# Places of three weight tables, order of their writes, and who adds the last channel's sums, in a wavelet convolution kernel

## The chip, the cores and the metric

One core of one Trainium2 chip runs the whole kernel. The metric is the device time of one execution in microseconds (us), lower is better. Engines: TensorE (PE; its weight loads are PEld), VectorE (DVE), ScalarE (ACT), GpSimd (POOL) and SyncE (SP), which here issues every DMA.

## The reference, cut to what matters

x is (8, 96, 224, 224) in float32. x is normalised by groups of 3 channels (32 groups), goes through a depthwise wavelet convolution, and is added to the result:

```python
cur = x
for i in range(3):                       # three Haar levels
    co = haar2d(cur)                     # ll, lh, hl, hh at half size
    cur = co[:, :, 0]
    level_coeffs.append(dwconv5x5(co, wconv_w[i]) * wscale[i])
next_ll = 0
for i in reversed(range(3)):
    co = level_coeffs[i]; co[:, :, 0] += next_ll
    next_ll = ihaar2d(co)
conv = dwconv5x5(x, base_w) * base_scale + base_b + next_ll
# layer: x_out = x + conv(groupnorm(x))
```

## The kernel before, in words

**Tiling.** A channel is one period. Its 8 images in 14 strips of 16 rows lie on 112 partitions (P); a channel of X is 16 * 224 = 3584 float32 a partition (FREE), in four parts (PARTS) of 896, each with a DMA of its own. X has six places (SLOTS), channel ch in place ch % 6. The loop over the 96 channels stands, written out in order, in the program of each engine, and they meet by semaphores.

**A period.** ScalarE normalises X into XN (`normalise`, three pieces). TensorE transposes XN in seven groups (`transposes`, g = 0 to 6) into PSUM. ScalarE copies each group as float16 into XH (`high_t`), and VectorE puts the rest, PSUM less XH, into XL (`low_t`). Haar products give XH1, XL1 and XH2, XL2 for levels 1 and 2 (`high_1`, `low_1`, `high_2`, `low_2`). Then come the products with the weight tiles TW0, TW1, TW2 (`own`, `outer`, `inner`, `level_2`, `own_1`, `outer_1`), which hold the kernels of a channel spread out as band matrices. The sums of level 0 go from PSUM onto X on VectorE (`final`); those of level 1 and 2 go to N1 and N2 on ScalarE (`n1_out`, `n2_out`); GpSimd adds N2 to N1 (`n1_add`, two instructions) and N1 to X (`x_add`, two for each of four parts), and SP stores each part (`store_part`). Groups of three channels share their statistics: VectorE takes `chan_stats` (8 instructions a channel) some channels ahead, at the end of period 0 for channels 3 and 4 at once.

XH and XL have 144 columns: 8 of zeros, 112 of data, 24 of zeros (SHIFT = 8). The products read shifted windows of them, so these border columns must be clear.

**The weight tables.** At the start VectorE works out all kernels of the 96 channels on 96 partitions, into ZP (float16, padded). From ZP each table lv is spread by 32 copies of 480 elements (`spread_table`), one for each of 32 entries, into a place in SBUF, and written from there to `table[lv]` in DRAM, one row for each channel. Later `load_tw(ch)` reads a channel's rows back in eight DMAs into one of two buffers of TW0, TW1, TW2. Entries of table 0 have PX = 480 elements; those of tables 1 and 2 have PXE = 672, with 96 zeros (EDGE) on either side, since a half of the tile is read from 96 elements further on.

Table 0 is spread into EA, a tile of its own. Tables 1 and 2 are both spread into EB, which lies over the places 3 to 5 of X; so table 2 is spread only when all of table 1 has landed in DRAM, and x of channels 3 to 5 is loaded only when all tables have. Each table is written in two DMAs: the first 16 channels (FIRST, semaphore `table_first`), then the other 80 (`table_in`).

**The order at the start**, engine by engine. SP: constants, x of channels 0 to 2, the tables in the order 1, 0, 2, each as soon as it is spread, the first 16 channels and the rest together; `load_tw(0)` when the three first parts have landed; x of channels 3 to 5 when all has landed; then the loop. ScalarE: clears of ZP, of the edges in EB, of TW, of XH's and XL's border columns, of XH1 to XL2; the Haar constants; `root(0)`; `normalise(0, 0..2)`; `high_t(0, 0..6)`. VectorE: kernels, table 1, table 0, statistics of channels 0 to 2, mean and variance with TensorE; then

```python
            dve.wait_ge(table_first[1], 16)
            dve.wait_ge(table_in[1], 16)
            spread_table(2, EB)
            for g in range(NG):
                low_t(0, g).then_inc(t_low, 1)
```

GpSimd does nothing until the first `n1_add`. TensorE transposes channel 0 and, in `period(0)`, waits for the weight tile and all seven low parts before its first product.

**The end.** Behind TensorE's last product (`outer_1(C - 1)`) come `n1_out` on ScalarE, `n1_add` and `x_add` of channel 95 on GpSimd, and its four stores.

## Time and profile before

| | |
|---|---|
| median of 3 runs | 1995.1 us (1986.3 to 2005.47) |
| the profiled execution: its time | 1988.8 us |
| its span, first to last instruction | 1987.0 us |
| granted TensorE clock over the span | 0.995 |
| busy: TensorE | 1816.6 us (91%) |
| busy: VectorE | 1469.0 us (74%) |
| busy: ScalarE, GpSimd | 957.6 us (48%), 964.6 us (49%) |
| DMA | 365.92 MB, mean 184 GB/s |

The median is of executions without a profile. Every duration and time below comes from the one profiled execution; its marks are us from the start of its span. A row of a group or of a timeline names the line of the kernel, the engine, the operation and the tiles as output<-input. L622 is the helper that issues nearly all products, L450 a copy of a table's spread, L235 a table's write, L202 and L208 the loads of a weight tile, L187 a load of x, L192 a store.

### The profile page before, as it was taken

The numbers are of one execution on the slowest core, as the hardware profiler recorded it, in microseconds if no ns is written. First come the engines' busy times: TensorE is split into PE (matmuls) and PEld (weight loads), VectorE is DVE, ScalarE is ACT, GpSimd is POOL, SyncE is SP. The second block draws the span as 40 slices with busy tenths as digits, with TensorE's granted clock in tenths as the row PEclk, the third lists the DMA queues.
The fourth block names the chain that finished last, engine by engine and source line by source line (L and its number), as shares of the span: only waits on it lengthen the run. The fifth ranks groups of instructions, "written<-read, shape, count | busy, mean of one in ns | idle before, by whom it ended". The sixth has DMA issues, their size and how long they took to land.

```text
span 1987.0 us, 92763 instructions
## 1 busy us (share of the span) xinstructions
PE 1816.6 (91%) x41696; PEld 1655.8 (83%) x41696; DVE 1469.0 (74%) x2814; ACT 957.6 (48%) x1490; POOL 964.6 (49%) x964
## 2 busy tenths in 40 slices
PE   0489999999999999999999999999999999999996
PEld 0388888888888888888888888888888888888886
DVE  7387777778777877777777777787877787777763
ACT  4245454544545454545454545545454545454542
POOL 0045454645455554545454545454554545454546
PEclk9999999999999999999999999999999999999998
DMA  8756666666666666666666666666666666666633
GB/s 232 203 150 177 195 180 191 183 198 184 193 186 187 197 178 189 185 200 174 197 179 193 182 194 179 200 186 186 194 183 188 186 199 179 187 179 202 180 110 102
DMA packets 148216, 365.92 MB, mean 184 GB/s; under 512 B 24656, under 2 KB 61520, under 8 KB 147536
## 3 DMA queue, kind: packets, MB, share of 16 engines
q1 hardware_dynamic: 147824, 360.00, 63.2%
q8 instruction: 331, 5.42, 1.1%
q14 instruction: 61, 0.50, 0.1%
HBM read 194.56 MB, written 165.35 MB: 181 GB/s over the span
## 4 chain that ended last, share of the span: by engine, by line
issue 51%; POOL 49%; POOLq 0%
POOL X L286 39%; POOL N L273 10%; POOLq L156 0%; POOLq L49 0%; POOLq L273 0%; POOLq L848 0%
## 5 line engine op out<-in xcount | busy, mean ns | idle before, releaser
L622 PE MATMUL O<-TW,XH 64*128 64x96 f16 (+3 forms) x16128 | 1070.6, 217 | 29.2 <-DMA TW<-table 19.3
L622 PEld LDWEIGHTS O<-TW,XH 64*128 64x128 f16 (+1 forms) x16128 | 781.6, 95 | 111.3 <-issue 72.7
L622 PE MATMUL O<-TW,XL 64*128 64x96 f16 (+3 forms) x8064 | 825.9, 216 | 2.7 <-issue 2.6
L286 POOL TENSOR_TENSOR X<-X,N 112x448 f32<-112x448 f32 x768 | 769.5, 1042 | 7.5
L273 POOL TENSOR_TENSOR N<-N 112x448 f32<-112x448 f32 x192 | 194.9, 1037 | 1010.3 <-ACT N L353 1010.3
L520 DVE SCALAR_TENSOR_TENSOR X<-O,X 112x896 f32<-112x896 f32 (+2 forms) x480 | 478.4, 997 | 71.8 <-PE O L622 68.2
L316 ACT ACTIVATE XH<-S 128x448 f16<-128x448 f32 x672 | 334.9, 542 | 386.8 <-PE S L615 312.6
L622 PEld LDWEIGHTS O<-TW,XL 64*128 64x128 f16 (+1 forms) x8064 | 517.1, 96 | 2.5 <-issue 2.3
L497 DVE TENSOR_TENSOR XL<-S,XH 128x448 f16<-128x448 f32 x672 | 394.8, 619 | 94.0 <-ACT XH L316 91.3
L456 DVE BATCH_NORM_STATS2 ST<-X 112x6 f32<-112x448 f32 x768 | 437.2, 613 | 1.4 <-DMA X<-in_x 1.2
L615 PE MATMUL S<-ident,XN 112*128 112x112 f32 x2688 | 339.2, 265 | 77.0 <-DVE XL L504 58.8
L622 PE MATMUL A<-TW,XH 64*128 64x80 f16 (+5 forms) x8256 | 398.5, 198 | 2.9 <-issue 2.6
L340 ACT ACTIVATE XN<-X,NB,RG 112x1024 f32<-112x1024 f32 (+1 forms) x288 | 397.0, 1379 | 1.3 <-DVE SQ L492 1.3
L622 PE MATMUL A<-TW,XL 64*128 64x96 f16 (+6 forms) x4128 | 367.4, 198 | 4.6 <-issue 4.5
L615 PEld LDWEIGHTS S<-ident,XN 112*128 112x128 f32 x2688 | 271.7, 143 | 109.3 <-issue 91.9
L622 PEld LDWEIGHTS A<-TW,XH 64*128 64x128 f16 (+1 forms) x8256 | 340.0, 96 | 5.0 <-issue 4.6
L504 DVE TENSOR_TENSOR XL<-S,XH 128x448 f16<-128x448 f32 x192 | 99.7, 561 | 294.6 <-ACT XH L322 294.6
L622 PEld LDWEIGHTS A<-TW,XL 64*128 64x128 f16 (+1 forms) x4128 | 243.9, 95 | 5.4 <-issue 5.3
L347 ACT ACTIVATE N<-A,bias 112x224 f32<-112x224 f32 x96 | 43.0, 447 | 311.7 <-PE A L622 311.7
L353 ACT ACTIVATE N<-A 112x896 f32<-112x896 f32 x96 | 88.1, 917 | 126.5 <-PE A L622 126.5
L322 ACT ACTIVATE XH<-S 128x448 f16<-128x448 f32 x192 | 84.0, 491 | 19.3 <-PE S L635 19.3
L327 ACT ACTIVATE XH<-S 128x224 f16<-128x224 f32 x96 | 34.3, 358 | 121.4 <-PE S L648 121.4
(56 smaller groups left out, 452.3 us busy)
## 6 DMA issues: line engine op xcount, KB each, us to landing
X<-in_x SPq DMA_DIRECT2D x384, 392.0 KB
out<-X SPq DMA_DIRECT2D x384, 392.0 KB
TW<-table SPq DMA_DIRECT2D x384, 72.0 KB, 2.4
TW<-table SPq DMA_DIRECT2D x384, 30.0 KB, 3.2
table<-X SPq DMA_DIRECT2D x2, 3360.0 KB, 26.0
table<-EA SPq DMA_DIRECT2D x1, 2400.0 KB, 36.9
table<-X SPq DMA_DIRECT2D x2, 672.0 KB, 13.3
table<-EA SPq DMA_DIRECT2D x1, 480.0 KB, 26.2
```

What stands on the lines that cost most here:

```text
L273: op = nc.gpsimd.tensor_tensor(v[:, :, a, :, :], v[:, :, a, :, :], n, ALU.add)
L286: op = nc.gpsimd.tensor_tensor(v[:, :, a, :, :], v[:, :, a, :, :], n, ALU.add)
L316: nc.scalar.activation(XH[:, ch % 2, 4 * g:4 * g + 4, SHIFT:SHIFT + P], src, ACT.Copy).then_inc(t_high, 1)
L322: nc.scalar.activation(XH1[:, 4 * h:4 * h + n, SHIFT:SHIFT + P], src, ACT.Copy).then_inc(h1_high, 1)
L340: nc.scalar.activation(dst, src, ACT.Identity, scale=RG[0:P, 0:1], bias=NB[0:P, 0:1]).then_inc(norm_done, 1)
L353: nc.scalar.activation(N1[0:P, :].rearrange("p (b n) -> p b n", b=2), A2[0:P, :, 0:4 * HC], ACT.Copy, scale=0.5 / (S_X * S_W)).then_inc(n1 ...
L456: op = nc.vector.bn_stats(ST[0:P, 8 * (ch % GC) + c, :], X[0:P, ch % SLOTS, c * PIECE:(c + 1) * PIECE])
L497: return nc.vector.tensor_tensor(XL[:, ch % 2, 4 * g:4 * g + 4, SHIFT:SHIFT + P], src, XH[:, ch % 2, 4 * g:4 * g + 4, SHIFT:SHIFT + P], AL ...
L504: nc.vector.tensor_tensor(XL1[:, 4 * h:4 * h + n, SHIFT:SHIFT + P], src, XH1[:, 4 * h:4 * h + n, SHIFT:SHIFT + P], ALU.subtract).then_inc( ...
L520: nc.vector.scalar_tensor_tensor(t, o, 1.0 / (S_X * S_W), t, ALU.mult, ALU.add).then_inc(fin, 1)
L615: op = nc.tensor.transpose(bank[:, n * P:(n + 1) * P], XN[0:P, at_n:at_n + 128], ident[:, :])
L622: op = nc.tensor.matmul(bank, lhs, rhs, start=not begun[0], stop=True, skip_group_check=True)
```

## The change

Table 2 has a place of its own in SBUF, EC, and is spread by ScalarE, ahead of its clears of XH1 to XL2. Table 0's place EA now lies over XH and XL, which so far lay in two tiles and now in one, XHL. The border columns of XH and XL are cleared by GpSimd, once table 0 has landed in DRAM in full, in eight instructions, and ScalarE waits for the first four ahead of the first `high_t(0, 0)`, for all eight behind the last. `normalise(0, 1)` and `normalise(0, 2)` stand between the high parts. An entry of tables 1 and 2 has zeros on its left side only (PXE = 576), the next entry's serve as its right, with 96 behind the last. On SP the first 16 channels of the three tables are written first, then the first weight tile is loaded, then the other 80 channels of tables 0, 1 and 2 are written; x of channels 3 to 5 waits for table 1 alone, and the tables' other waits stand ahead of the tile of channel 16. For channel 95, GpSimd adds the first quarter of the sums and VectorE the other three; the store of part 1 is issued first.

```diff
-    PXE = PX + 2 * EDGE
+    PXE = PX + EDGE
...
-        XH = sb("XH", [128, 2, 4 * NG, MCOL], f16)
-        XL = sb("XL", [128, 2, 4 * NG, MCOL], f16)
+        XHL = sb("XHL", [128, 2, 2, 4 * NG, MCOL], f16)
+        XH, XL = XHL[:, 0, :, :, :], XHL[:, 1, :, :, :]
...
-        EA = sb("EA", [C, 32 * PX], f16)
+        EC = sb("EC", [C, 32 * PXE + EDGE], f16)
...
+        EA = XHL[0:C, :, :, :, :].rearrange("p a b n m -> p (a b n m)")[:, 0:32 * PX]
+        EB = X[0:C, 3:6, :].rearrange("p s n -> p (s n)").bitcast(f16)[:, 0:32 * PXE + EDGE]
+        PLACE = (EA, EB, EC)
...
         def _(sp):
...
-            for lv, tile in ((1, EB), (0, EA), (2, EB)):
+            for lv in (1, 0, 2):
                 sp.wait_ge(spread[lv], 1)
-                for c0, c1, s in ((0, FIRST, table_first), (FIRST, C, table_in)):
-                    sp.dma_start(table[lv].ap()[c0:c1, :], tile[c0:c1, :]).then_inc(s[lv], 16)
-            sp.wait_ge(pads_clear, 12)
+                sp.dma_start(table[lv].ap()[0:FIRST, :], PLACE[lv][0:FIRST, :]).then_inc(table_first[lv], 16)
+            sp.wait_ge(pads_clear, 4)
             for lv in range(LV):
                 sp.wait_ge(table_first[lv], 16)
             load_tw(0)
-
             for lv in range(LV):
-                sp.wait_ge(table_in[lv], 16)
+                sp.dma_start(table[lv].ap()[FIRST:C, :], PLACE[lv][FIRST:C, :]).then_inc(table_in[lv], 16)
+
+            sp.wait_ge(table_in[1], 16)
             for ch in range(GC, SLOTS):
                 for q in range(PARTS):
                     load_part(ch, q, x_place(ch))
             for ch in range(C):
+                if ch + 1 == FIRST:
+                    for lv in range(LV):
+                        sp.wait_ge(table_in[lv], 16)
...
-            for q in range(PARTS):
+            for q in (1, 0, 2, 3):
                 store_part(C - 1, q, x_place(C - 1))
...
         def _(pool):
+            pool.wait_ge(table_first[0], 16)
+            pool.wait_ge(table_in[0], 16)
+            for b in range(2):
+                for t in (XH, XL):
+                    for m0, m1 in ((0, SHIFT), (SHIFT + P, MCOL)):
+                        nc.gpsimd.memset(t[:, b, :, m0:m1], 0.0).then_inc(columns_clear, 1)
+            for ch in range(C - 1):
+                n1_add(ch, PARTS)
+                x_add(ch, PARTS)
+            n1_add(C - 1, 1)
+            x_add(C - 1, 1)
...
         def _(act):
+            act.wait_ge(patch_done, 1)
+            act.wait_ge(edges_clear, 4)
+            for dst, src in spread_places(2):
+                op = nc.scalar.activation(dst, src, ACT.Copy)
+            op.then_inc(spread[2], 1)
...
             root(0)
-            for n in range(3):
-                normalise(0, n)
-            act.wait_ge(pads_clear, 12)
-            for g in range(NG):
+            normalise(0, 0)
+            act.wait_ge(pads_clear, 8)
+            act.wait_ge(columns_clear, 4)
+            for g in (0, 1):
                 high_t(0, g)
+            normalise(0, 1)
+            for g in (2, 3):
+                high_t(0, g)
+            normalise(0, 2)
+            for g in (4, 5, 6):
+                high_t(0, g)
+            act.wait_ge(columns_clear, 8)
...
         def _(dve):
-            dve.wait_ge(table_first[1], 16)
-            dve.wait_ge(table_in[1], 16)
-            spread_table(2, EB)
...
+            wait(dve, n1_evac, at(1, C - 1, 1))
+            for a in range(2):
+                v, n = n1_pairs(1, PARTS, a)
+                op = nc.vector.tensor_tensor(v, v, n, ALU.add)
+            link(op)
+            wait(dve, fin, at(UNITS, C - 1, UNITS))
+            for q in range(1, PARTS):
+                for a in range(2):
+                    v, n = x_pairs(C - 1, q, a)
+                    op = nc.vector.tensor_tensor(v, v, n, ALU.add)
+                op.then_inc(last_added, 1)
```

`spread_places(lv)` yields the 32 pairs of places that `spread_table` copied between; `n1_pairs` and `x_pairs` are the views that `n1_add` and `x_add` used, cut to rows or to a part.

## Rows read from the trace of the kernel before

**Rows 1.** Windows: us, busy (x instructions) of each engine, granted clock, DMA share, GB/s.

```profile
30.00:53.00 23.00, 2.79 (x12) 2.31 (x12) 15.00 (x58) 4.99 (x6) 0.00 (x0) 1.00 0.87 271
...
96.00:102.00 6.00, 6.00 (x61) 5.88 (x58) 2.01 (x3) 1.53 (x3) 0.00 (x0) 0.52 0.95 226
...
130.00:1930.00 1800.00, 1725.21 (x39764) 1572.99 (x39759) 1368.75 (x2551) 900.46 (x1406) 924.37 (x920) 1.00 0.64 186
```

**Rows 2.** Timeline of ScalarE, its clears: start, us, engine, line, operation, tiles.

```profile
8.68 2.13 ACT L306 ACTIVATE TW<-TW 128x768 uint32<-128x768 uint32 x3
...
12.59 0.67 ACT L311 ACTIVATE XH<-XH 128x576 uint32<-128x576 uint32 x1
```

**Rows 3.** Timeline of SP's DMA issues, 17 to 92 us.

```profile
17.62 0.81 SPq L235 DMA_DIRECT2D table<-X  x2
23.82 1.89 SPq L235 DMA_DIRECT2D table<-EA  x2
53.26 2.39 SPq L235 DMA_DIRECT2D table<-X  x2
63.43 7.93 SPq L202 DMA_DIRECT2D TW<-table  x4
...
76.80 10.25 SPq L187 DMA_DIRECT2D X<-in_x  x12
87.09 1.92 SPq L202 DMA_DIRECT2D TW<-table  x4
89.06 2.49 SPq L208 DMA_DIRECT2D TW<-table  x4
```

**Rows 4.** DMA issues of 0:30, 53:64 and 87:92: KB, median us to landing.

```profile
table<-X SPq DMA_DIRECT2D x1, 3360.0 KB, 28.8
table<-EA SPq DMA_DIRECT2D x1, 2400.0 KB, 36.9
table<-X SPq DMA_DIRECT2D x1, 672.0 KB, 16.5
...
table<-X SPq DMA_DIRECT2D x1, 3360.0 KB, 23.1
table<-X SPq DMA_DIRECT2D x1, 672.0 KB, 10.1
...
TW<-table SPq DMA_DIRECT2D x4, 30.0 KB, 13.1
```

**Rows 5.** Timeline of ScalarE, channel 0's normalisations and first high parts.

```profile
40.91 3.93 ACT L340 ACTIVATE XN<-X,NB,RG 112x1024 f32<-112x1024 f32 x3 [1.32 <-DVE SQ L492]
...
44.75 0.94 ACT L316 ACTIVATE XH<-S 128x448 f16<-128x448 f32 x2
```

**Rows 6.** Timelines of VectorE and TensorE, the stops of the start; [idle before <-releaser].

```profile
46.94 6.29 DVE L450 COPY X<-ZP 96x480 f16<-96x480 f16 x32 [6.07 <-DMA table<-X]
...
54.44 1.73 PE L615 MATMUL S<-ident,XN 112*128 112x112 f32 x8 [10.48 <-DVE XL L497]
...
60.76 0.62 DVE L497 TENSOR_TENSOR XL<-S,XH 128x448 f16<-128x448 f32 x1 [1.00 <-ACT XH L316]
...
78.17 0.32 PE L622 MATMUL O<-TW,XH 64*128 64x80 f16 x4 [18.02 <-DMA TW<-table]
...
103.22 8.52 DVE L456 BATCH_NORM_STATS2 ST<-X 112x6 f32<-112x448 f32 x16
...
112.41 1.73 PE L615 MATMUL S<-ident,XN 112*128 112x112 f32 x8 [4.27 <-DVE XL L504]
```

**Rows 7.** The tail: timelines of GpSimd and SP, and one window.

```profile
1972.60 2.02 POOL L273 TENSOR_TENSOR N<-N 112x448 f32<-112x448 f32 x2 [5.01 <-ACT N L353]
...
1976.74 6.74 SPq L192 DMA_DIRECT2D out<-X  x4
...
1978.00:1986.00 8.00, 0.00 (x0) 0.00 (x0) 0.00 (x0) 0.00 (x0) 4.65 (x5) 0.50 0.72 200
```

**Rows 8.** Timeline of VectorE, a sum of two SBUF operands at the start.

```profile
4.18 0.47 DVE L407 TENSOR_TENSOR XN<-XN 96x300 f32<-96x300 f32 x1 [4.18 <-DMA XN<-in_base_scale]
```

93 lines of the change are left out of this document (49 added, 44 removed).

## The prediction, made before the change was run

> **What bounds the kernel now.** I read the windows first. Over the 1800 us from 130 to 1930 TensorE is busy 1725.2 us at the full clock [rows 1]. That is 96%, its weight loads lie beneath it, and no line of the diff is in the loop that runs there. So nothing can be won in the middle: the change stands or falls by the start, up to the point where the channels run evenly, and by the tail behind TensorE's last product. I read these two by the timelines and the landings.
>
> At the start the first convolution product begins at 78.17 us, after 18.02 us in which TensorE waited for the weight tile alone [rows 6]. Follow it back. The weight tile's eight loads are issued from 63.43 us, because SP waits until the first 16 channels of table 2 have landed: issued at 53.26 [rows 3], landed 10.1 us later [rows 4], at 63.4. That write waits for VectorE, which could not spread table 2 before 46.94 us [rows 6]: the table shares its place EB with table 1, whose 80 remaining channels were issued at about 18.0 and landed 28.8 us later, at 46.8. And the small loads, once issued, stand behind the 3360 KB of table 2 in the same queue. The spread costs a second time: it lies on VectorE ahead of the low parts of channel 0, so the transposes stand still until 54.44 [rows 6].
>
> Behind this stand two more stops. x loads of channels 3 to 5 go out from 76.80 to 87.05 [rows 3] and the second weight tile behind them, its last load issued at 90.95 and landed 13.1 us later [rows 4], at 104.1. Then VectorE runs the 16 statistics of channels 3 and 4, 103.22 to 111.74, ahead of the Haar parts of channel 1, and TensorE idles 4.27 us until 112.41 [rows 6]. I use 112.41 as the last mark of the start: from there on the order of work is the same in both kernels.
>
> **The change part by part: the start.** I build the new times from marks of this trace; all are estimates.
>
> Table 2 on ScalarE. Its place is its own (EC), so it waits only for ZP, which VectorE has filled by 11.30 (the first spread, next in order). ScalarE is through its clears of TW at 10.81 [rows 2]; one edge clear of 1536 elements, 1.3 to 1.6 us by the rates below, goes, one comes, and two small clears and the two haar casts are added ahead of it, so it starts near 11.5. It has 32 copies of 480 elements. The trace has no such copy on ScalarE; near it stand the clears: 576 elements in 0.67 us, and three of 704 on average in 2.13, 0.71 each from start to start [rows 2]. That makes 0.48 (by the 0.71) to 0.59 us (by the 0.67, less 96 elements) each. I take 0.53, so 17 us, and the spread ends at 28.5 (27 to 30.5). This is hidden: the first write of table 1, issued at 17.62, landed only 16.5 us later [rows 4], at 34.1, since x of channels 0 to 2 was ahead of it. Only above some 0.7 us per copy would ScalarE be late. VectorE's statistics and ScalarE's root are unchanged.
>
> First rows of all three tables. They now stand together behind x, with nothing between. Each is 16 rows, one for each of the 16 DMA engines; the third, issued at 28.5, lands between 35 and, if it takes the 10.1 us that it took before, 39. I take 37.5.
>
> First weight tile. The eight issues take 4.4 us on SP when the queue is not clogged (87.09 and 89.06 [rows 3]), where they took 12 behind table 2. So it is issued by 42 and lands by 45. It is no longer what TensorE waits for.
>
> The new wait. EA now lies over XH and XL. GpSimd waits for the rest of table 0 to land, then clears the border columns of XH and XL, and ScalarE's first high part waits for that. Behind that wait on ScalarE stand everything of channel 0 from the first high part on and two of the three normalisations; VectorE waits with it, and TensorE's transposes 2 to 6. So what was a wait for the tile becomes a wait for table_in[0]. It is issued at 42, behind the tile's loads. It moves 2400 KB. At the mean rate of the stretch from 30 to 53 us, 271 GB/s [rows 1], that is 9 us plus about 2 us to land; by the landings it is more: table 0's rest landed at 61.1 (issued about 24.2, 36.9 us [rows 4]) and table 1's at 46.8, in the same queue, so 14.2 us for one table after the other. I take 12.8 (11 to 17, the upper end by table 2's 23.1 us for 3360 KB [rows 4]), so it lands at 54.8.
>
> Four clears on GpSimd. The trace has no strided clear on it; a sum of 448 took 1.01 us there [rows 7], the clears have 224 or 672 half-width elements, so four of them take from 0.4 (nearly free) to 4 us; the second four are off the path until channel 1. I take 1.5: columns clear at 56.3.
>
> Then the chain of channel 0. From the first transpose after the stop (54.44) to the last low part (60.76 and 0.62) it took 6.9 us [rows 6]. Now two high parts (0.94 [rows 5]) and one normalisation (about 1.2 of the three in 3.93 [rows 5]) come before it, and the longest normalisation (about 1.7, including the wait between) falls inside. Sum 10.8: the first product starts at 67.1 instead of 78.17, **11 us earlier** (bounds by the table and the clears: 61 to 74).
>
> Does that survive to the mark at 112.41? Two paths reach it. By VectorE: 103.22 less 78.17 is 25.05 us from the first product to the statistics, so 92.1; with 8.5 for them and the 0.7 to TensorE it is 101.4. By the second weight tile: x loads 3 to 5 wait for table 1's rest (its landing is 12 us behind table 0's, near 67), and table 2's rest is still ahead of them. Before, from the first of these issues (76.80) to the tile's landing (104.1) were 27.3 us; with about 3 for what is left of table 2, it is 97.3, and the mark follows 8.3 us less the 4.3 stop later, at 101.4. Both give the same, so the 11 us are kept, and no more: even if the first product came sooner, the DMA queue would hold the second tile. TensorE was also granted 0.52 of its clock from 96 to 102 [rows 1], so nearly all of that time its level of 1.2 instead of 2.4 GHz; I leave one such stretch in the new kernel, since it idles for some us before channel 1 there too.
>
> Edge halving. Entries of tables 1 and 2 shrink from 672 to 576 halves, 3360 to about 2900 KB. At 271 GB/s this is 1.7 us per table, already inside the 12 us above.
>
> **The tail.** N1 leaves ScalarE at 1972.5; GpSimd then takes 2.02 us for N1 and eight sums of about 1.0 for X, and the four stores are issued from 1976.74, the last at 1982.68 [rows 7]; the span ends at 1987.0, 4.3 us later. Now VectorE takes three quarters. A VectorE sum of 300 f32 elements took 0.47 us [rows 8], so 336 take 0.5 and 448 at most 0.7; I take 0.6. VectorE: 1.0 for N1, then 1.2 a part: parts 1 to 3 ready at 1974.9, 1976.1, 1977.3. GpSimd: 0.5 and 2.0, part 0 at 1975.2. By issue the end would be 1977.3 + 4.3 = 1981.6. But the stores are then no longer spread out: 1.6 MB have to leave, and the stretch 1978 to 1986 moved 200 GB/s at a share of 0.72 [rows 7], so at most 278, 5.8 us. The 1.6 MB that left between 1978 and 1986 were issued from 1976.74 and the span ended at 1987.0, so from the first issue at 1974.9 it is 1.3 us to the first data, 5.8 for them and 1.0 behind: 1983.0. So **4.0 us** less (2.5 to 5).
>
> No row has a VectorE sum of two SBUF tiles beside a GpSimd sum. If they exclude each other, VectorE's 4.6 and GpSimd's 2.5 us add up to 7.1, the last issue is at 1979.7 and the end at 1984.0: 3.0 less instead of 4.0. I keep 4.0, and give the other an even chance; it moves the sum by 1 us and no case. The Trainium skill (SBUF — State Buffer, Who interferes with whom) states that a VectorE instruction with two SBUF inputs and a GpSimd instruction that reads SBUF block each other for the whole instruction. By that rule the tail's gain would be the smaller one; by the rows alone either is open.
>
> **Sum.** 11.0 + 4.0 = 15 us. The profiled execution took 1988.8 us (span 1987.0), so it would take 1973.8. The median of the three runs shown is 1995.1, 0.3% above, and the runs lie 19 us apart; 15 off the median is 1980. I say 1978, between the two and nearer the median. A measurement of this kernel tells about 1%, 20 us, from no change, so the likeliest case, though a true gain, counts as the same.
>
> **Rivals.**
> - A, chance 0.23: table writes run at the better rate throughout. Table 0's rest lands by 50, table 1's at 58, the first product is at 61 and the second tile lands by 88; the mark comes at 92 to 94, 19 us earlier, and with the tail 23: 1972 by the median. For it: table 0's rest now runs first, with no x or table ahead of it on any DMA engine. Against: each of the three tables took 14 us or more here from the landing before it, where its bytes at 271 GB/s are 9 to 13.
> - B, chance 0.15: the gain is lost at the second tile. x of channels 3 to 5 goes out behind the 2900 KB rest of table 2; if this takes its 23.1 us again from a landing of table 1 at 72, the second tile lands near 103 to 105, the mark stays near 108 to 112, and only 4 to 8 us are won: 1989.
> - C, slower, chance 0.05: the new wait for table 0's rest. It decides from the point where it lands later than 65.9 (78.17 less 10.8 and 1.5). If it again needs its 36.9 us [rows 4] from the issue at 42, it lands at 79, the first product is at 91, 13 us late, and the loops behind it follow: 9 us slower with the tail's gain, 2004.
> - D, chance 0.03: ScalarE's copies take 0.9 us or more, end after 40, and everything behind shifts: a gain of 5, 1990.
> The forecast itself (a gain of 9 to 20) has 0.54.
>
> **Range and chances.** The likeliest case runs from 1975 to 1986 by the median. To hold 8 in 10 I go to A's far side below, with the profiled execution's level, 1962, and to B above, 1992. Faster by over 1%: most of A and the upper edge of the forecast, 0.28; within 1%: 0.68; slower: 0.04, the heavier part of C.
>
> **What would show it.** Right: 32 ScalarE copies from about 11.5 to 28.5; the first tile landing near 45; ScalarE idle from 42 until GpSimd's clears near 55, and they right behind the landing of table 0's rest; the first product near 67; SP's x loads of channels 3 to 5 from about 67; a TensorE wait for TW before channel 1; the transposes of channel 2 near 101; last stores issued by 1978 on the old scale, their data back to back. Wrong: a first product before 61 or after 74; table 0's rest taking under 10 or over 17 us; the second tile no later than TensorE wants it; VectorE's last sums over 0.9 us each; or an even stretch whose mean period is not the old one.

## The result, and the profile after

| | before | after |
| --- | --- | --- |
| median of 7 runs each, us | 2001.35 (1986.3 to 2006.1) | 1987.06 (1984.8 to 1996.6) |
| ratio of the times, run beside run | 1 | 0.9949, 95% interval 0.9929 to 0.9969 |
| profiled execution (its span) | 1988.8 (1987.0) | 1987.0 (1985.3) |
| first product of TensorE | 78.17 | 74.33 |
| second weight tile landed | 104.06 | 104.12 |
| mark: transposes of channel 2 | 112.41 | 109.95 |
| from ScalarE's last N1 to the end of the span | 14.5 | 11.5 |

The change is a gain: by the ratio 10.2 us, 6 to 14. The forecast was 15, and its time of 1978 lies 9 us under the measured one. The profiled execution of before was one of the fastest that this kernel ever ran (35 later runs of it lie between 1993.4 and 2015.6, median 2002.4). So the two spans, 1.7 us apart, say nothing of the gain, and each part must be read from its own marks.

The start first. SP's timeline of the kernel after, in the columns of [rows 3] (start, us, issue, count):

```profile
17.63 0.35 SPq L257 DMA_DIRECT2D table<-X  x1
23.83 0.32 SPq L257 DMA_DIRECT2D table<-XHL  x1
27.22 0.30 SPq L257 DMA_DIRECT2D table<-EC  x1
43.03 1.69 SPq L224 DMA_DIRECT2D TW<-table  x4
44.76 2.53 SPq L230 DMA_DIRECT2D TW<-table  x4
47.34 0.58 SPq L263 DMA_DIRECT2D table<-XHL  x1
47.96 0.42 SPq L263 DMA_DIRECT2D table<-X  x1
...
71.76 15.35 SPq L205 DMA_DIRECT2D X<-in_x  x12
```

The DMA issues of 17 to 30 us and of 47 to 50, in the columns of [rows 4]; the last number is what a write took from issue to landing:

```profile
table<-X SPq DMA_DIRECT2D x1, 579.0 KB, 15.8
table<-EC SPq DMA_DIRECT2D x1, 579.0 KB, 15.7
...
table<-X SPq DMA_DIRECT2D x1, 2895.0 KB, 23.8
table<-EC SPq DMA_DIRECT2D x1, 2895.0 KB, 34.5
table<-XHL SPq DMA_DIRECT2D x1, 2400.0 KB, 14.2
```

The timelines of ScalarE, GpSimd, TensorE and VectorE, with the idle time before a group and its releaser:

```profile
11.31 15.89 ACT L359 ACTIVATE EC<-ZP 96x480 f16<-96x480 f16 x32
...
63.47 0.98 ACT L367 ACTIVATE XHL<-S 128x448 f16<-128x448 f32 x2 [21.31 <-POOL XHL L328]
...
61.68 3.36 POOL L328 MEMSET XHL<- 128x224 f16 x8 [61.24 <-DMA table<-XHL]
...
74.33 0.86 PE L680 MATMUL O<-TW,XHL 64*128 64x80 f16 x18 [1.39 <-DVE XHL L545]
...
99.14 8.51 DVE L504 BATCH_NORM_STATS2 ST<-X 112x6 f32<-112x448 f32 x16
...
109.95 0.99 PE L673 MATMUL S<-ident,XN 112*128 112x112 f32 x8 [0.37 <-DVE XL L552]
```

The story of the first product is as forecast in kind: the tile's loads are issued at 43.03, behind the three first parts, and TensorE no longer waits for the tile but for the chain that begins when table 0's rest lands. But the whole story is late: the third first part needs 15.7 us from 27.2, so lands at 42.9. Table 0's rest is issued at 47.34 and lands 14.2 us later, at 61.6. GpSimd clears at once, and ScalarE's high parts start 63.47, with 21.31 us of waiting ahead of them. The 10.9 us from there to 74.33 are the chain.

Behind it most of the gain is lost. Table 1's rest, 23.8 us from 47.96, lands at 71.75, and the x loads of channels 3 to 5 go out at 71.76. Their twelve issues take SP 15.35 us where they took 10.25 [rows 3], since the rest of table 2 is ahead of them until 82.9 (48.4 + 34.5). The second weight tile lands at 104.12, no earlier than before. TensorE's waits between 60 and 118 us (total, count, longest), and the window of the three us after that stop, in the columns of [rows 1]:

```profile
PE O L680 <- DMA TW<-table: 5.5, 1, 5.5
```

```profile
104.00:107.00 3.00, 2.83 (x76) 2.84 (x78) 3.00 (x6) 0.33 (x1) 0.00 (x0) 0.50 0.02 5
```

TensorE waits 5.5 us for this tile and then works at 0.50 of its clock, its level of 1.2 GHz, before the mark. The 4.27 us stop in front of the mark [rows 6] is 0.37 now, since VectorE's 16 statistics lie from 99.14 inside the wait for the tile. What is left at the mark is 2.5 us.

Last the tail, by the timelines of VectorE and GpSimd, against [rows 7]:

```profile
1973.76 1.13 DVE L639 TENSOR_TENSOR N<-N 112x336 f32<-112x336 f32 x2 [2.86 <-ACT N L404]
1974.92 5.05 DVE L645 TENSOR_TENSOR X<-X,N 112x448 f32<-112x448 f32 x6
...
1975.54 2.82 DVE L645 TENSOR_TENSOR X<-X,N 112x448 f32<-112x448 f32 x2
...
1978.28 1.68 DVE L645 TENSOR_TENSOR X<-X,N 112x448 f32<-112x448 f32 x3
...
1973.80 1.34 POOL L310 TENSOR_TENSOR N<-N 112x112 f32<-112x112 f32 x2 [5.02 <-ACT N L404]
1975.21 2.66 POOL L319 TENSOR_TENSOR X<-X,N 112x448 f32<-112x448 f32 x2
```

The rows of x2 and x3 are the same timeline, cut to 1975.7 to 1978.2 us and from 1978.4 us on. VectorE's six sums take 0.84 us on average, but that average mixes two cases. The two that run beside GpSimd's take 1.45 us each, the last three, when GpSimd is done, 0.61; the first, partly beside it, takes 0.70. GpSimd's two take 1.29 and 1.41 us, where alone it needed 1.03 (1.0 from one start to the next [rows 7]). The sums end at 1980.0, and the tail is 3.0 us shorter, not 4.0.

### The profile page after: what moved, and what is told of

The parts are those of the page before. It is cut to its first block, busy times and chain, and to the rows that moved or that the text cites. A ratio compares the mean times of both kernels' runs of the same rounds, so it can differ in the third digit from the quotient of the medians.

```text
span 1985.3 us, 92774 instructions
## 1 busy us (share of the span) xinstructions
PE 1816.1 (91%) x41696; PEld 1655.2 (83%) x41696; DVE 1469.2 (74%) x2790; ACT 971.7 (49%) x1520; POOL 961.4 (48%) x966
## 4 chain that ended last, share of the span: by engine, by line
PE 43%; issue 27%; POOL 21%; ACT 3%; DMA 2%; DVE 2%; SPq 0%; DVEq 0%; POOLq 0%
PE O L680 25%; POOL X L319 17%; PE A L680 9%; PE S L673 8%; POOL N L310 4%; DVE XL L552 1%; ACT XH L373 1%; ACT XN L391 1%; ACT EC L359 1%; PE S L706 1%; DMA table<-EC 1%; DMA table<-XHL 1%; DMA out<-X 1%; PE S L653 0%; PE S L693 0%
## 5 line engine op out<-in xcount | busy, mean ns | idle before, releaser
L680 PE MATMUL O<-TW,XHL 128*128 128x192 f16 (+3 forms) x24192 | 1163.3, 217 | 18.9 <-issue 11.6
L680 PEld LDWEIGHTS O<-TW,XHL 64*128 64x128 f16 (+1 forms) x24192 | 1007.9, 95 | 101.7 <-issue 77.1
L568 DVE SCALAR_TENSOR_TENSOR X<-O,X 112x896 f32<-112x896 f32 (+2 forms) x480 | 478.2, 996 | 70.7 <-PE O L680 67.1
L367 ACT ACTIVATE XHL<-S 128x448 f16<-128x448 f32 x672 | 334.8, 542 | 398.5 <-PE S L673 299.7
L545 DVE TENSOR_TENSOR XHL<-S,XHL 128x448 f16<-128x448 f32 x672 | 394.6, 618 | 117.8 <-ACT XHL L367 114.8
L552 DVE TENSOR_TENSOR XL<-S,XH 128x448 f16<-128x448 f32 x192 | 99.7, 561 | 281.9 <-ACT XH L373 281.9
L373 ACT ACTIVATE XH<-S 128x448 f16<-128x448 f32 x192 | 84.0, 491 | 2.5 <-PE S L693 2.5
L693 PE MATMUL S<-XHL,haar 128*32 128x448 f16 (+1 forms) x1536 | 82.7, 334 | 0.4 <-issue 0.4
L693 PEld LDWEIGHTS S<-XHL,haar 128*32 128x32 f16 x1536 | 32.4, 96 | 24.8 <-issue 1.6
## 6 DMA issues: line engine op xcount, KB each, us to landing
table<-X SPq DMA_DIRECT2D x1, 2895.0 KB, 23.8
table<-EC SPq DMA_DIRECT2D x1, 2895.0 KB, 34.5
table<-XHL SPq DMA_DIRECT2D x1, 2400.0 KB, 14.2
```

The source lines that it names most:

```text
L367: nc.scalar.activation(XH[:, ch % 2, 4 * g:4 * g + 4, SHIFT:SHIFT + P], src, ACT.Copy).then_inc(t_high, 1)
L373: nc.scalar.activation(XH1[:, 4 * h:4 * h + n, SHIFT:SHIFT + P], src, ACT.Copy).then_inc(h1_high, 1)
L545: return nc.vector.tensor_tensor(XL[:, ch % 2, 4 * g:4 * g + 4, SHIFT:SHIFT + P], src, XH[:, ch % 2, 4 * g:4 * g + 4, SHIFT:SHIFT + P], AL ...
L552: nc.vector.tensor_tensor(XL1[:, 4 * h:4 * h + n, SHIFT:SHIFT + P], src, XH1[:, 4 * h:4 * h + n, SHIFT:SHIFT + P], ALU.subtract).then_inc( ...
L568: nc.vector.scalar_tensor_tensor(t, o, 1.0 / (S_X * S_W), t, ALU.mult, ALU.add).then_inc(fin, 1)
L680: op = nc.tensor.matmul(bank, lhs, rhs, start=not begun[0], stop=True, skip_group_check=True)
```

## The experiments

Twelve runs: the two kernels given once more, nine others, and one of these nine a second time (best_again). Each was timed beside the kernel before; a ratio is to that kernel, with its 95% interval. The runs from ctrl_before to start_only in the table share one chip, those from late_t2 to tail_dve a second, best and before_spread a third, best_stats and best_again a fourth. All marks are from one trace each. "TensorE idle" is its idle time from 150 to 1960 us that no other engine and no DMA ended.

| kernel | ratio | first product | mark | tail | TensorE idle |
| --- | --- | --- | --- | --- | --- |
| before (first trace) | | 78.17 | 112.41 | 14.5 | 17.8 |
| after (first trace) | 0.9949 (0.9929 to 0.9969) | 74.33 | 109.95 | 11.5 | 20.6 |
| ctrl_before | 0.9991 (0.9970 to 1.0012) | 76.26 | 111.37 | 14.5 | 34.7 |
| ctrl_after | 0.9948 (0.9929 to 0.9967) | 72.94 | 106.91 | 12.0 | 26.5 |
| tail_only | 0.9970 (0.9950 to 0.9990) | 76.69 | 109.44 | 11.9 | 28.1 |
| start_only | 0.9999 (0.9980 to 1.0019) | 73.47 | 107.06 | 14.5 | 32.9 |
| late_t2 | 1.0202 (1.0177 to 1.0228) | 73.13 | 105.32 | 11.9 | 29.7 |
| spread16 | 0.9907 (0.9882 to 0.9932) | 62.09 | 98.05 | 11.4 | 33.0 |
| full_order | 0.9954 (0.9936 to 0.9972) | 70.45 | 105.41 | 12.0 | 25.9 |
| tail_dve | 0.9955 (0.9937 to 0.9974) | 72.44 | 105.85 | 10.9 | 29.6 |
| best | 0.9915 (0.9890 to 0.9941) | 63.29 | 98.57 | 10.9 | 31.3 |
| before_spread | 0.9961 (0.9938 to 0.9984) | 71.26 | 104.95 | 14.5 | 21.9 |
| best_stats | 0.9912 (0.9890 to 0.9934) | 62.19 | 93.66 | 10.9 | 31.5 |
| best_again | 0.9933 (0.9906 to 0.9961) | 62.56 | 94.92 | 10.9 | 31.7 |

### Both kernels again on one chip

The kernel before and the kernel after, unchanged.

> The kernel before, unchanged, as a control: a second trace of it and the width of 'no change'. Theory 1 (the change wins 3 us at the start and 3 us in the tail, and what else the two profiled executions differ by is the chance of single periods in the even stretch): ratio 0.997 to 1.003; its start shows the same marks as the first trace within 2 us (first product near 78, transposes of channel 2 near 112), and the even stretch differs from the first trace's by up to 10 us, in single periods. Rival (the start of the kernel before varies, and its slow executions have a late start): the marks of the start move by 5 us or more in this trace.

> The changed kernel, unchanged, as a control. Theory 1: first product at 74 +- 2 us, second weight tile landing at 104 +- 2, ratio 0.997. Rival: the start varies from run to run, first product anywhere from 67 to 80; ratio 0.995 as in the seven runs.

The kernel before against itself gives 0.9991, so its interval holds 1, as it must. The gain of after is measured a second time, 0.9948. I had expected 0.997, by the 6 us that the marks of the first pair show; the ratio came out as the rival had it, though the start's marks hardly moved (the second tile landed at 101.1, where I had said 104 +- 2). The timelines of TensorE, ctrl_before and then ctrl_after:

```profile
76.26 0.31 PE L622 MATMUL O<-TW,XH 64*128 64x80 f16 x4 [15.76 <-DMA TW<-table]
...
111.37 1.73 PE L615 MATMUL S<-ident,XN 112*128 112x112 f32 x8 [5.64 <-DVE XL L504]
```

```profile
72.94 0.86 PE L680 MATMUL O<-TW,XHL 64*128 64x80 f16 x18 [1.39 <-DVE XHL L545]
...
106.91 0.99 PE L673 MATMUL S<-ident,XN 112*128 112x112 f32 x8 [0.48 <-DVE XL L552]
```

On one chip the mark moves 4.5 us and the tail 2.5: 7 us can be placed, of the 10.4 (7 to 14) that the ratio gives. The second tile lands at 101.0 and 101.1, so here too it comes no sooner.

These runs also show where the spans of one kernel differ. The windows of the even stretch, first trace of before and ctrl_before:

```profile
150.00:1960.00 1810.00, 1735.19 (x40015) 1582.45 (x40009) 1369.66 (x2545) 903.96 (x1413) 926.79 (x923) 1.00 0.64 184
```

```profile
150.00:1960.00 1810.00, 1722.15 (x39672) 1569.05 (x39665) 1362.39 (x2534) 899.10 (x1404) 920.65 (x918) 1.00 0.65 184
```

The same program at the same clock does 0.9% less in the same 1810 us. TensorE's waits there, the largest row of each, again before and ctrl_before, total, count and longest:

```profile
PE O L622 <- issue: 9.1, 18, 1.2
```

```profile
PE O L622 <- issue: 16.5, 28, 2.2
```

The idle time is that which the profile calls "issue": TensorE stands though nothing that the profile shows holds it, 17.8 us in all against 34.7. From the evacuation of channel 2 to that of channel 95 the traces of all these kernels but late_t2 take 1823.7 to 1842.7 us; with this idle time taken off, 1803.6 to 1811.0. So most of the 19 us between traces is these stops. One of them in ctrl_before, in TensorE's timeline, and the DMA queues of the 0.9 us about the time in which it began:

```profile
883.58 0.44 PE L622 MATMUL O<-TW,XH 128*128 128x160 f16 x4 [2.22 <-issue]
```

```profile
q8 instruction: 1, 0.02, 8.1%
```

Queue 8 carries instructions, here one packet of 16384 bytes. I looked at 26 stops of 0.9 us or more in three traces (before, ctrl_before, start_only) in the records of single packets: each ended 1.1 to 1.7 us after such a packet had. Such a packet comes every 5.7 us on average, so of stops at random moments one in ten would do so. That is a coincidence in time in 26 of 26 cases, not an experiment: no kernel here changed the size or the timing of its instruction stream. What it means for the reader is plain all the same: a single trace pair can't tell 10 us of the middle from nothing.

### The tail alone, the start alone

tail_only is the kernel before with the tail's share of the change:

```diff
-            for q in range(PARTS):
+            for q in (1, 0, 2, 3):
                 store_part(C - 1, q, x_place(C - 1))
...
-            n1_add(C - 1)
-            x_add(C - 1)
+            n1_add(C - 1, 1)
+            x_add(C - 1, 1)
...
+            for q in range(1, PARTS):
+                for a in range(2):
+                    v, n = x_pairs(C - 1, q, a)
+                    op = nc.vector.tensor_tensor(v, v, n, ALU.add)
+                op.then_inc(last_added, 1)
```

start_only is the kernel after with the whole last channel on GpSimd:

```diff
-            n1_add(C - 1, 1)
-            x_add(C - 1, 1)
+            n1_add(C - 1, PARTS)
+            x_add(C - 1, PARTS)
...
-            for q in range(1, PARTS):
-                for a in range(2):
-                    v, n = x_pairs(C - 1, q, a)
-                    op = nc.vector.tensor_tensor(v, v, n, ALU.add)
-                op.then_inc(last_added, 1)
```

> The kernel before with the tail alone: the last channel's sums shared. Theory 1 (VectorE and GpSimd sums of two SBUF tiles hinder each other): VectorE's sums take 0.84 us, GpSimd's 1.33, the span behind N1's evacuation is 11.6 us instead of 14.5, so 2.9 us less, ratio 0.9985. Rival (all of the measured 10 us comes from the start): the tail's part is under 1.5 us. The start's marks are those of the kernel before, first product at 78.

> The changed kernel without its tail (all sums of the last channel on GpSimd). Theory 1: first product at 74, transposes of channel 2 at 110 instead of 112.4, 3 us less than before, ratio 0.9985. Rival (all of the measured 10 us comes from the start): ratio 0.995 or 0.996, tail of 14.5 us unchanged.

tail_only: the tail is 11.9 us, 2.5 to 2.6 less, and the ratio 0.9970 says 6 us (2 to 10). start_only has its mark at 107.06, 4.3 us before that of ctrl_before, and its tail as before; its ratio of 0.9999 (at the interval's edge 4 us less) hardly admits those 4.3 us. The two halves add up to 6 us, the whole is 10.4, and all of these agree only within their intervals. The tail's 2.5 us and the start's 2.5 to 4.5 are shown by marks; 3 of the 10 us have no place in the traces. The start's share is the less certain: its mark scatters between traces of the same start, 112.41, 111.37 and 109.44 with the old one (before, ctrl_before, tail_only) and 109.95, 106.91, 107.06 and 105.85 with the new one (after, ctrl_after, start_only, tail_dve). VectorE's six sums take 5.05 us in tail_only, as in after, and GpSimd's eight 7.95 in start_only.

### Table 2's rest out of the way (late_t2)

To test whether table 2's rest holds back the second tile, it is written in ten pieces of 8 channels in periods 2 to 11:

```diff
-            for lv in range(LV):
+            for lv in (0, 1):
                 sp.dma_start(table[lv].ap()[FIRST:C, :], PLACE[lv][FIRST:C, :]).then_inc(table_in[lv], 16)
...
                     load_tw(ch + 1)
+                if 2 <= ch < 12:
+                    c0 = FIRST + 8 * (ch - 2)
+                    sp.dma_start(table[2].ap()[c0:c0 + 8, :], EC[c0:c0 + 8, :]).then_inc(table_in[2], 16)
```

> The changed kernel with the rest of table 2 written in ten pieces of 8 channels during channels 2 to 11, instead of ahead of x of channels 3 to 5. Theory (the second weight tile is held by x of channels 3 to 5, and these by the 2900 KB of table 2 on the same DMA engines): table 1's rest still lands near 71, the 12 issues of x take 10.3 us again instead of 15, the second tile lands at 95 to 98 instead of 101 to 104, the transposes of channel 2 come 2 to 5 us earlier than in the changed kernel of the same chip, then by VectorE's statistics at the earliest. Rival (x of channels 3 to 5 alone fills the queue until the tile): the tile lands at 101 or later and nothing moves.

SP's timeline; VectorE's wait for x between 120 and 360 us (total, count, longest); then the DMA queues of 150.35 to 151.0 us (packets, MB, share of 16 engines):

```profile
70.55 10.27 SPq L205 DMA_DIRECT2D X<-in_x  x12
```

```profile
DVE ST L507 <- DMA X<-in_x: 40.0, 8, 7.5
```

```profile
q1 hardware_dynamic: 64, 0.34, 472.7%
```

The first half of the test is clear: with table 2's rest gone the x loads take 10.27 us of SP again, not 15.35, and the second tile lands at 97.2, instead of 101.1 in ctrl_after and 100.1 in tail_dve, which ran on the same chip. The mark gains less, 105.32 against 106.91 and 105.85, where I had expected 2 to 5 us: VectorE's statistics, no longer hidden in the wait for the tile, hold TensorE for 4.0 us ahead of it. And the kernel is 40 us slower than the kernel before, 50 slower than after. VectorE waits for x 40.0 us in all, eight times, in the periods of the pieces. The packets say why: 64 packets that moved in a window of 0.65 us have 472.7% of it, 49 us, and eight of them are rows of 37056 bytes. Taken singly these eight rows of neighbour partitions take 5.7 to 6.0 us each (5.3 to 7.1 over all ten pieces), and the x loads and stores behind them on their eight DMA engines wait. Eight rows in some 5.8 us are 51 GB/s. This I had not expected, and it led to the next kernel.

### The same bytes from partitions apart (spread16)

In place of channels 0 to 15 the first part takes every sixth, still 16 rows; the rest goes in five writes of 16 rows. Nothing else changes but the waits' constants, and the second tile now waits for the whole tables.

```diff
-                sp.dma_start(table[lv].ap()[0:FIRST, :], PLACE[lv][0:FIRST, :]).then_inc(table_first[lv], 16)
+                sp.dma_start(table[lv].ap()[0:C:6, :], PLACE[lv][0:C:6, :]).then_inc(table_first[lv], 16)
...
-                sp.dma_start(table[lv].ap()[FIRST:C, :], PLACE[lv][FIRST:C, :]).then_inc(table_in[lv], 16)
+                for c0 in range(1, 6):
+                    sp.dma_start(table[lv].ap()[c0:C:6, :], PLACE[lv][c0:C:6, :]).then_inc(table_in[lv], 16)
```

> The changed kernel with every sixth channel (16 of them) in the first part of a table instead of channels 0 to 15, and the rest in five DMAs of 16 rows, each again every sixth channel; the table waits stand ahead of the second tile. Theory A (16 neighbouring partitions of SBUF are read through few ports, so 16 DMA engines that all read there hinder each other: 4.5 us for a row of 30720 bytes and 5.8 for one of 37056, where later rows take 1.1 and 1.4): the first rows take 1.1 to 2 us, the third first part lands near 36 instead of 42, the first tile at 43, the rest of table 0 near 54, the first product at 67 to 69. Theory B (the DRAM side or the start of a burst is slow): first rows take 4 us or more again, third first part at 42.

The DMA issues of 17 to 30 us, TensorE's timeline, and its wait for the second tile:

```profile
table<-X SPq DMA_DIRECT2D x1, 579.0 KB, 13.8
table<-EC SPq DMA_DIRECT2D x1, 579.0 KB, 6.7
```

```profile
62.09 0.86 PE L681 MATMUL O<-TW,XHL 64*128 64x80 f16 x18 [1.39 <-DVE XHL L546]
```

```profile
PE O L681 <- DMA TW<-table: 8.6, 1, 8.6
```

The third first part takes 6.7 us, not 15.7, and lands at 33.9; the first product is at 62.09, 10 to 12 us before that of after, ctrl_after and tail_dve. That is more than I had expected by theory A (36 and 67 to 69), partly since table 0's rest takes 11.0 us from issue to landing, not 14.2. The DMA packets while these parts move, of after from 35 to 38 us and of spread16 from 31.2 to 33:

```profile
q1 hardware_dynamic: 28, 0.52, 151.6%
```

```profile
q1 hardware_dynamic: 32, 0.48, 62.6%
```

In after, 0.52 MB are 14 rows of 37056 bytes (the other 14 packets have under 512 bytes), and they took 1.516 x 3 x 16 = 73 us of DMA engine time, 5.2 us a row. In spread16, 13 rows took 0.626 x 1.8 x 16 = 18 us, 1.4 a row. Taken singly, 13 of the 16 rows of table 2's first part took 5.5 to 5.8 us: 16 x 37056 bytes in 5.7 us are 104 GB/s for the whole write. Table 0's rows of 30720 bytes took 4.4 us in the median, against 1.16 in spread16. But table 1's first part, from the same 16 partitions, shows nothing of this: behind the x loads, 14 of its 16 rows took 1.4 to 1.8 us, in after as in ctrl_after. Why these are spared, the runs don't show.

The Trainium skill (SBUF — State Buffer, Door 1: The DMA port swizzle) states that partitions 0 to 15 reach only 4 of the 16 SBUF ports, and that 104 GB/s was measured for them. The slow rows of this case's traces agree: 104 GB/s for sixteen neighbours and, for eight, which by the page's port table reach 2 ports, half of it, 51. Table 1's fast rows do not fit it. One rival stays open: spread16 moves the rows apart in DRAM as well as in SBUF, and no kernel here changed one without the other. That eight neighbour rows took as long as sixteen, though half as many moved at once, speaks for the SBUF side by the page's table, but no run tests it alone.

The rest of the gain shows in the ratio, 0.9907, some 8 us better than after. TensorE now waits 8.6 us for the second tile (91.89), so even here the tile of channel 1 bounds the start.

### Places without the new order (full_order), sums all on VectorE (tail_dve)

full_order keeps the three places and ScalarE's spread but writes each table's first part and rest together, as before the change; the tile's loads come behind all of them:

```diff
                 sp.dma_start(table[lv].ap()[0:FIRST, :], PLACE[lv][0:FIRST, :]).then_inc(table_first[lv], 16)
+                sp.dma_start(table[lv].ap()[FIRST:C, :], PLACE[lv][FIRST:C, :]).then_inc(table_in[lv], 16)
...
             load_tw(0)
-            for lv in range(LV):
-                sp.dma_start(table[lv].ap()[FIRST:C, :], PLACE[lv][FIRST:C, :]).then_inc(table_in[lv], 16)
```

tail_dve gives VectorE the whole last channel:

```diff
-                v, n = n1_pairs(1, PARTS, a)
+                v, n = n1_pairs(0, PARTS, a)
-            for q in range(1, PARTS):
+            for q in range(PARTS):
```

> The changed kernel with the order of writes of the kernel before on SP: each table in full as soon as it is spread, the first weight tile behind all of them. Places, ScalarE's spread and the tail stay. Theory (the tile ahead of the rest is worth little, since the wait for table 0's rest is the later one): table 0's rest lands near 58 to 61 as it does now, the tile lands near 73 to 78 and is what TensorE waits for, the first product at 73 to 78, so 0 to 4 us later than with the new order. Rival (the new order is what gives the gain): the tile lands after 80 and the first product is later than before, 82 or more.

> The changed kernel with all sums of the last channel on VectorE and none on GpSimd, parts stored in order. Theory (sums of two SBUF tiles on VectorE and GpSimd hinder each other): alone VectorE's sums of 448 start every 0.57 us instead of 0.84, N1's two take 1.2 and X's eight 4.6, and the time from the end of N1's evacuation to the end of the span is 10.3 to 10.8 us instead of 11.5 to 12.0, then by the stores. Rival (0.84 us is the price of such a sum itself): N1 1.7 and X 6.7 us, 12.7 us behind N1's evacuation, 0.8 us more than shared.

SP's and TensorE's timelines of full_order, and VectorE's of tail_dve:

```profile
58.87 6.12 SPq L224 DMA_DIRECT2D TW<-table  x4
...
68.51 10.76 SPq L205 DMA_DIRECT2D X<-in_x  x12
...
70.45 0.86 PE L679 MATMUL O<-TW,XHL 64*128 64x80 f16 x18 [2.22 <-DMA TW<-table]
...
105.41 1.73 PE L672 MATMUL S<-ident,XN 112*128 112x112 f32 x8 [5.43 <-DVE XL L551]
```

```profile
1978.50 1.16 DVE L637 TENSOR_TENSOR N<-N 112x448 f32<-112x448 f32 x2 [2.86 <-ACT N L402]
1979.70 4.37 DVE L643 TENSOR_TENSOR X<-X,N 112x448 f32<-112x448 f32 x8
```

full_order: ratio 0.9954 against 0.9948, mark 105.4 against 106.9 (105.85 in tail_dve, on the same chip). I had expected the first product 0 to 4 us later; it came 2 us sooner than in tail_dve, though TensorE did wait for the tile last, as I had said. "First weight tile ahead of the tables' rest" is worth nothing; the start's gain comes with the places (and the shorter entries) and ScalarE's spread, which weren't tried apart. The windows of 28 to 43 us, after and then full_order, in the columns of [rows 1]:

```profile
28.00:43.00 15.00, 1.82 (x8) 1.68 (x9) 10.96 (x30) 3.49 (x6) 0.00 (x0) 1.00 0.84 138
```

```profile
28.00:43.00 15.00, 1.84 (x8) 1.70 (x9) 10.94 (x30) 3.48 (x6) 0.00 (x0) 1.00 1.07 314
```

In after the DMA engines are 0.84 busy there and move only 138 GB/s, for the first parts' slow rows stand alone in the queue. With the rests issued early, 314 GB/s move in the same time, and the x loads go out 2 us sooner (68.51 against 70.65 in tail_dve).

tail_dve: without GpSimd beside them VectorE's sums take 0.62 us each and start every 0.54 us (eight in 4.37), against 1.45 us beside GpSimd, and GpSimd's alone take 1.03 against 1.29 and 1.41. Beside each other, one sum of each took some 1.4 us, where one behind the other they would start 0.54 and 0.99, together 1.53 us, apart: next to nothing ran at the same time. The last sum ends 5.6 us behind N1's evacuation instead of 6.2, and the tail is 10.9 us, 0.6 to 1.1 shorter than with the work shared (11.5 to 12.0). The two engines lose more by each other than the sharing gives. The ratio, 0.9955, can't tell 1 us.

### Versions that beat both (best, best_again, best_stats, before_spread)

best joins tail_dve with the first parts of spread16, and writes table 2's last four pieces in the first four periods, from partitions apart:

```diff
+            for lv, c1 in ((0, 6), (1, 6), (2, 2)):
+                for c0 in range(1, c1):
+                    sp.dma_start(table[lv].ap()[c0:C:6, :], PLACE[lv][c0:C:6, :]).then_inc(table_in[lv], 16)
...
+                if ch < 5:
+                    sp.wait_ge(table_in[2], 16 * (ch + 1))
                 if not past_end(ch + 1):
                     load_tw(ch + 1)
+                if ch < 4:
+                    sp.dma_start(table[2].ap()[ch + 2:C:6, :], EC[ch + 2:C:6, :]).then_inc(table_in[2], 16)
```

best_again is the same kernel once more. best_stats also deals the 16 statistics of channels 3 and 4 over the steps of period 0, behind the finals of steps 1, 2 and 3:

```diff
+                elif ch == 0:
+                    chan_stats(3, 0, 2)
...
+                    chan_stats(3, 2, 6)
...
+                    chan_stats(3, 6, 8)
+                    chan_stats(4, 0, 2)
...
-                    chan_stats(3, 0, 8)
-                    chan_stats(4, 0, 8)
+                    chan_stats(4, 2, 8)
```

before_spread is the kernel before with only the partitions dealt apart:

```diff
-                for c0, c1, s in ((0, FIRST, table_first), (FIRST, C, table_in)):
-                    sp.dma_start(table[lv].ap()[c0:c1, :], tile[c0:c1, :]).then_inc(s[lv], 16)
+                for c0 in range(6):
+                    s = table_in if c0 else table_first
+                    sp.dma_start(table[lv].ap()[c0:C:6, :], tile[c0:C:6, :]).then_inc(s[lv], 16)
```

> The changed kernel with three things together: every table written in six pieces of every sixth channel; pieces 2 to 5 of table 2 written one a channel, behind the tiles of channels 1 to 4; all sums of the last channel on VectorE. Theory (neighbouring partitions hinder each other, and table 2's rest holds x of channels 3 to 5 and the second tile): pieces take 1.1 to 2.5 us per row wherever they stand, no period of channels 1 to 5 is over 21 us; first product at 62; second tile lands at 84 to 88 instead of 92; transposes of channel 2 at 92 to 95; tail 10.9 us. Against the kernel before 0.988 to 0.991. Rival (a table's write in the even stretch costs by its bytes, as it did in ten pieces of 8 neighbours): periods 1 to 4 of 23 us or more, ratio 0.995 or above.

> The kernel before with nothing changed but the rows of its table writes: six DMAs of every sixth channel for each table instead of channels 0 to 15 and 16 to 95. Theory (neighbouring partitions are the price): table 1 landed by 43 instead of 47, table 2's first piece lands 2 to 3 us behind its issue instead of 9 to 10, the tile's loads behind the other five pieces land near 68 instead of 76 to 78, the second tile near 93; 6 to 9 us less, ratio 0.996. Rival (it pays only with the changed places): first product at 75 or later, ratio 0.999 or above.

> The kernel with the six-piece tables, table 2's rest late and the tail on VectorE, and the statistics of channels 3 and 4 no longer together at the end of period 0: 10 of the 16 lie between the sums of period 0, where VectorE idles, 6 at its end. Theory (with the tables out of the way the next bound of the start is VectorE's 8.5 us of statistics, behind which TensorE idled 5.0 us): this stop shrinks to 2 us or less, the transposes of channel 2 come 3 to 5 us sooner than in the same kernel without it, ratio 0.989. Rival (x of channels 3 and 4 has not landed by then, VectorE waits for it ahead of the sums that TensorE needs): period 0 grows by as much, the mark stays near 98.

> The six-piece kernel once more, as the control of the run beside it: transposes of channel 2 at 96 to 100, a stop of 3 to 5 us for VectorE's Haar parts ahead of them, ratio 0.989 to 0.993. Theory on the even stretch (its length moves by TensorE's idle time that no release ends, 18 to 36 us in the traces so far): the time from channel 2's to channel 95's N2 evacuation is 1806 us and that idle time, within 3 us.

TensorE's timelines, of best, best_again, best_stats and before_spread:

```profile
98.57 1.73 PE L673 MATMUL S<-ident,XN 112*128 112x112 f32 x8 [4.96 <-DVE XL L552]
```

```profile
94.92 1.73 PE L673 MATMUL S<-ident,XN 112*128 112x112 f32 x8 [4.12 <-DVE XL L552]
```

```profile
93.66 0.99 PE L679 MATMUL S<-ident,XN 112*128 112x112 f32 x8 [0.67 <-DVE XL L552]
```

```profile
71.26 0.32 PE L623 MATMUL O<-TW,XH 64*128 64x80 f16 x4 [15.77 <-DMA TW<-table]
```

With the pieces taken from partitions apart, writing table 2 in the loop costs nothing like late_t2's 50 us: best is at 0.9915, some 17 us under before. Its second tile lands at 89.0 (84 to 88 said), its mark is at 98.57 (92 to 95 said), and what holds TensorE now is VectorE's statistics (4.96 us); best_stats moves these. Its mark of 93.66 is 4.9 us before best's, but only 1.3 before that of best_again, which is best once more on the chip of best_stats: 94.92. The stop shrinks from 4.12 to 0.67 us, while the second tile lands 1.6 us later, at 88.0. So the 3 to 5 us that I had expected at the mark are not shown. The ratio of best_stats, 0.9912, is no better than best's, and best_again has 0.9933: two measurements of one kernel 4 us apart. All of them are faster than the kernel before. Against after the single intervals overlap, and the gain of 3 to 8 us shows only over the group: the four ratios with partitions apart and the new places lie from 0.9907 to 0.9933, the four with neighbours and both halves of the change from 0.9948 to 0.9955. The even stretch of best_again, less its idle time, is 1805.5 us, as expected (1806 within 3). before_spread alone gets 8 us (3 to 12) out of the kernel before, nearly as much as the whole change; its first product comes at 71.26 (75 or later said the rival), its second tile at 97.9, where I had said 93.

## Why the prediction was half right

The direction, the chain of causes and the part that is worth nothing in the middle held; the 15 us were half as much again as the 10.2 measured. By steps:

- **ScalarE's copies**: said 0.53 us each, 11.5 to 28.5; measured 0.497, 11.31 to 27.20. Rival D is out.
- **First rows of all three tables** ("I take 37.5", 35 to 39): this is the step that failed. It landed at 42.9. I had taken "16 rows, one for each of the 16 DMA engines" as the whole of the matter and the 10.1 us of one such write [rows 4] as its worst case. Once x is through, near 30.5, three such writes stand one behind another, their rows at 1.6, then 4.5, then 5.7 us, and they take what the rows add up to. spread16 shows it: the same number of rows of the same size, taken from partitions apart, landed at 33.9.
- **First weight tile**: 4.4 us of issue said, 4.3 measured, but 5 us later, 43.0 to 47.3.
- **The new wait for table 0's rest**: right in kind; 12.8 us said, 14.2 measured (11 to 17 said). From issue 47.3 this gives 61.6, not 54.8.
- **Clears and chain**: 1.5 us said, 1.9 from the landing to the high parts; the chain 10.8 said, 10.9 measured. First product 74.33, not 67.1: 5.3 us of it from the first parts and the tile, 1.4 from table 0's rest, the remainder here.
- **Survival to the mark** ("Does that survive to the mark at 112.41?"): said "the 11 us are kept". Rival B (0.15) came true instead. The path by the second tile was the right one to look at, but I gave table 2's rest 3 us of the way. x loads issued at 71.76 (67 said), the tile 32.4 us after them (30.3 said), the mark 5.8 after the tile (4.1 said), TensorE at half clock in between: 109.95 instead of 101.4. So 4.8 of these 8.5 us come down from the late first parts, 2.1 stand ahead of the tile and 1.7 behind it. Rival B's figures came true, but not by its mechanism: it gave table 2's rest 23.1 us behind table 1's landing, and it took 11.2 (71.7 to 82.9). late_t2 took table 2's rest out of this way; the tile came 3 to 4 us sooner and the mark 0.5 to 1.6.
- **Edge halving**: not tested by itself.
- **The tail**: said 4.0, or 3.0 if the engines exclude each other, at even chances; measured 3.0 in the first pair and 2.5 on one chip. The term that failed is VectorE's "I take 0.6" for every sum: right alone (0.61), but the two beside GpSimd took 1.45, so the last sum ended 6.2 us behind N1's evacuation and not 4.8. The Trainium skill's rule (SBUF — State Buffer, Who interferes with whom) gave the better number, and the traces nearly agree with it: one sum of each engine took some 1.4 us where a full block would make 1.53.
- **"Nothing can be won in the middle"**: true for the change, but I took the even stretch as the same length in every execution, and it varies by 19 us with TensorE's idle time that nothing in the profile ends. That isn't in the sum, but it decides the time: from 1995.1 as the base I came to 1978; the median of before over more runs is 2001 to 2004.

Rival A, the better write rate throughout, is out for this kernel, and is nearly what spread16 gets: first product 62.09, mark 98. Against A I had written that each table took 14 us or more from the landing before it; that was misread, for by the rows table 1's rest took 12.7 (34.1 to 46.8), table 0's 14.3 and table 2's 13.3.

What stays open: start_only's ratio, which shows hardly any of the 4.3 us that its trace shows at the mark; where 3 of the 10 us of the whole gain lie; why table 1's first rows are spared; whether DRAM has a part in the slow rows; and whether the instruction packets cause TensorE's stops or only come with them.

## What to carry to other kernels

A DMA of few large rows should take its rows from partitions far apart: ask not only how many DMA engines it uses but which partitions they read, since a stride of six instead of one took most rows of two of the three first parts from 5.7 and 4.4 us to 1.4 and 1.2, and freed the queue for what stood behind. When a wait is removed at the start of a pipeline, follow the second item of the same queue to its landing as carefully as the first; here 4 us were won at the first product and nothing at the second tile. VectorE and GpSimd side by side on sums of two SBUF operands are hardly two engines: in this tail it was better to give all of them to the faster one. And split an average before you build on it: 0.84 us a sum was two of 1.45 and three of 0.61.

## What the runs showed of the hardware that I had not expected

- Rows of 37056 bytes from 16 neighbour partitions took 5.7 us each (104 GB/s together), from eight neighbours 5.3 to 7.1 us (51 GB/s together in the first of these looked at), and from partitions six apart 1.4 us; but 14 rows of one of these writes, behind the x loads, took only 1.4 to 1.8. A small write of the slow sort holds up what stands behind it on its DMA engines: ten of them cost some 50 us against the same kernel without them in the loop.
- In 1810 us of the even stretch TensorE stood 18 to 35 us, in stops of at most 2.8 us, with nothing in the profile to wait for; the 26 of 0.9 us or more that I examined, in three traces, ended 1.1 to 1.7 us after an instruction packet of 16384 bytes had ended.
- Twelve DMA issues took SP 10.3 us when no table write was ahead of them (before, late_t2) and 15.35 behind 2895 KB of one (after).
- Beside each other, VectorE's sum of 448 f32 took 1.45 us and GpSimd's 1.29 to 1.41; alone 0.62 and 1.03.
